# Performer attention: one head per matmul on TensorE's two column halves in the weighted sums of values

### What does this kernel compute?

```python
def softmax_kernel_features(data, proj, is_query):          # proj: 44 x 16
    data_dash = einsum('bhnd,md->bhnm', data / sqrt(sqrt(d)), proj)
    diag_data = sum(data**2, -1, keepdims=True) * 0.5 / sqrt(d)
    stab = max(data_dash, -1) if is_query else max(data_dash)
    return ratio * (exp(data_dash - diag_data - stab) + EPS)
q1, k1 = features of q, features of k
kv   = einsum('bhnm,bhnd->bhmd', k1, v)                      # 44 x 16 per head
ksum = sum(k1, axis=2)                                       # 44 per head
z    = 1 / einsum('bhnm,bhm->bhn', q1, ksum)
out  = einsum('bhnm,bhmd->bhnd', q1, kv) * z
return out @ W_proj + b_proj
```

### What was edited?

A weighted sum takes one head: 44 feature columns and a column of ones are held, and 34 value columns (17 weighted, 17 unweighted) are streamed. Even heads write partitions 0 to 44 of the bank and odd heads partitions 64 to 108. A tile has twelve matmuls instead of six. No result belongs to a wrong head, so the masks go, and copies take their place. The features of two heads stand 64 partitions apart from then on, in the kept sums, in the EPS matmul and in the turned query features (108 columns instead of 88); the rows between are zeroed once by GpSimd at the start.

```diff
-    PW, HV = 2 * M + 1, HD + 1
-    W34, VW = 2 * HV, 4 * HV
+    PW, HV = 64 + M + 1, HD + 1
+    FR, W34 = 64 + M, 2 * HV
+    HALVES = ((0, 0), (1, 64))
...
-        e = sb("e", [R, RING, PAIRS, PW])
-        v1 = sb("v1", [R, RING, PAIRS, VW])
-        raw = sb("raw", [PW, 2, PAIRS, VW])
-        kvo = sb("kvo", [2 * M, B, PAIRS, W34])
-        vso = sb("vso", [2 * M, B, PAIRS, W34])
+        e = sb("e", [R, RING, H, M + 1])
+        v1 = sb("v1", [R, RING, H, 2, HV])
+        raw = sb("raw", [PW, 2, PAIRS, 2, HV])
+        kvo = sb("kvo", [FR, B, PAIRS, W34])
+        vso = sb("vso", [FR, B, PAIRS, W34])
...
+                for i, a in enumerate((raw, kvo, vso)):
+                    pool.memset(a[:], 0.0).then_inc(filled, 1)
+                    pool.wait_ge(filled, 4 + i)
...
-                        dve.tensor_tensor(kvo[:, b], raw[0:2 * M, b % 2, :, 0:W34],
-                                          own34[:].unsqueeze(1).broadcast_to([2 * M, PAIRS, W34]), ALU.mult).then_inc(kvown, 1)
+                        for a, o in HALVES:
+                            ins = dve.tensor_copy(kvo[o:o + M, b, :, a * HV:(a + 1) * HV], raw[o:o + M, b % 2, :, 0, :])
+                        ins.then_inc(kvown, 1)
...
-                        dve.tensor_tensor(vso[:, b], PS[0:2 * M, VB + b % 2, 0:PAIRS * W34].rearrange("p (j x) -> p j x", x=W34),
-                                          own34[:].unsqueeze(1).broadcast_to([2 * M, PAIRS, W34]), ALU.mult).then_inc(vsown, 1)
+                        for a, o in HALVES:
+                            ins = dve.tensor_copy(vso[o:o + M, b, :, a * HV:(a + 1) * HV],
+                                                  PS[o:o + M, VB + b % 2, 0:PAIRS * HV].rearrange("p (j x) -> p j x", x=HV))
+                        ins.then_inc(vsown, 1)
...
-                        act.activation(raw[:, b % 2], PS[0:PW, VB + b % 2, 0:PAIRS * VW].rearrange("p (j x) -> p j x", x=VW), ACT.Copy) \
-                           .then_inc(rawc, 1)
+                        for a, o in HALVES:
+                            ins = act.activation(raw[o:o + M + 1, b % 2].rearrange("p j a d -> p (j a d)"),
+                                                 PS[o:o + M + 1, VB + b % 2, 0:PAIRS * W34], ACT.Copy)
+                        ins.then_inc(rawc, 1)
...
                         for j in range(PAIRS):
-                            ins = pe.matmul(PS[0:PW, VB + b % 2, j * VW:(j + 1) * VW], e[0:r, u % RING, j, :], v1[0:r, u % RING, j, :],
-                                            start=t == 0 and j == 0, stop=t == T - 1, skip_group_check=True)
+                            for a, o in HALVES:
+                                h = 2 * j + a
+                                ins = pe.matmul(PS[o:o + M + 1, VB + b % 2, j * W34:(j + 1) * W34], e[0:r, u % RING, h, :],
+                                                v1[0:r, u % RING, h].rearrange("p a d -> p (a d)"),
+                                                start=t == 0 and j == 0, stop=t == T - 1, skip_group_check=True)
                         ins.then_inc(kvacc, 1)
...
-                        pe.matmul(PS[0:2 * M, VB + b % 2, 0:PAIRS * W34], epsrow[:], raw[:, b % 2, :, W34:VW], start=True, stop=True) \
+                        pe.matmul(PS[0:FR, VB + b % 2, 0:PAIRS * HV], epsrow[:], raw[:, b % 2, :, 1, :], start=True, stop=True) \
...
-                            ins = pe.transpose(PS[0:2 * M, TB + j // 3, j % 3 * R:(j % 3 + 1) * R],
-                                               f[:, u % 4, j * 2 * M:(j + 1) * 2 * M], ident[0:R, 0:R])
+                            ins = pe.transpose(PS[0:FR, TB + j // 3, j % 3 * R:(j % 3 + 1) * R],
+                                               f[:, u % 4, j * 128:j * 128 + FR], ident[0:R, 0:R])
```

More of the change, by code:

```diff
@@ L177, in early_weights @@
     pf.bp = sb(pf_ctx, "pf_bp", [R, D])
-    pf.own34 = sb(pf_ctx, "pf_own34", [2 * M, 2 * (HD + 1)])
-    pf.epsrow = sb(pf_ctx, "pf_epsrow", [2 * M + 1, 2 * M])
+    pf.epsrow = sb(pf_ctx, "pf_epsrow", [64 + M + 1, 64 + M])
     pf.eps = sb(pf_ctx, "pf_eps", [128, 1])
@@ L224, in patch_tokens @@
         wT = sb("wT", [C, 2, KC, NC, 2 * PC])
-        own = sb("own", [2 * M, 2])
         projT = sb("projT", [128, KP, D])
@@ L365, in _ @@
                                    base=0, pattern=[[-1, R]], channel_multiplier=1)
-                pool.memset(own[:], 1.0).then_inc(owned, 1)
                 pool.memset(pf.epsrow[:], 0.0).then_inc(owned, 1)
                 pool.memset(pf.eps[:], 1e-4)
[L369 to L375, removed]
+                pool.wait_ge(owned, 1)
+                for o in (0, 64):
+                    pool.affine_select(out=pf.epsrow[:, o:o + M], in_=pf.epsrow[:, o:o + M], compare_op=ALU.not_equal, fill=1e-4,
+                                       base=-o - M, pattern=[[0, M]], channel_multiplier=1)
                 pool.wait_ge(varied, 1)
@@ L443, in _ @@
                 place(dve, NG3 - 1)
-                dve.wait_ge(owned, 4)
-                dve.tensor_copy(pf.own34[:].rearrange("p (a d) -> p a d", d=HV), own[:].unsqueeze(2).broadcast_to([2 * M, 2, HV]))
             @block.tensor
@@ L571, in performer @@
     TB, NB, RB = 4, 6, 7
-    PW, HV = 2 * M + 1, HD + 1
-    W34, VW = 2 * HV, 4 * HV
-    wK, wQ, wp, bp, own34, epsrow, eps = k.pf.wK, k.pf.wQ, k.pf.wp, k.pf.bp, k.pf.own34, k.pf.epsrow, k.pf.eps
+    PW, HV = 64 + M + 1, HD + 1
+    FR, W34 = 64 + M, 2 * HV
+    HALVES = ((0, 0), (1, 64))
+    wK, wQ, wp, bp, epsrow, eps = k.pf.wK, k.pf.wQ, k.pf.wp, k.pf.bp, k.pf.epsrow, k.pf.eps
     spill = nc.dram_tensor("pf_spill", (B, PC, NC * NP), F32, kind="Internal").ap()
@@ L595, in performer @@
         w = wz[0:R]
-        e = sb("e", [R, RING, PAIRS, PW])
-        v1 = sb("v1", [R, RING, PAIRS, VW])
-        raw = sb("raw", [PW, 2, PAIRS, VW])
-        kvo = sb("kvo", [2 * M, B, PAIRS, W34])
-        vso = sb("vso", [2 * M, B, PAIRS, W34])
-        kvn = sb("kvn", [2 * M, 2, PAIRS * 2 * HD])
-        kvd = sb("kvd", [2 * M, 2, PAIRS * 2 * HD])
+        e = sb("e", [R, RING, H, M + 1])
[3 more added lines that the diff above has]
+        vso = sb("vso", [FR, B, PAIRS, W34])
+        kvn = sb("kvn", [FR, 2, PAIRS * 2 * HD])
+        kvd = sb("kvd", [FR, 2, PAIRS * 2 * HD])
         warm = sb("warm", [128, 16])
@@ L606, in performer @@
         dq = sb("dq", [R, 2, H])
-        f = e[:].rearrange("p r j m -> p (r j m)")[:, 0:4 * H * M].rearrange("p (i n) -> p i n", i=4)
-        fT = sb("fT", [2 * M, 2, PAIRS, R])
+        f = e[:].rearrange("p r h m -> p (r h m)")[:, 0:4 * H * 64].rearrange("p (i n) -> p i n", i=4)
+        fT = sb("fT", [FR, 2, PAIRS, R])
         z = wz[:].rearrange("p b t h -> p (b t h)")[:, 0:3 * R]
@@ L700, in _ @@
                 pool.wait_ge(powed, 1)
-                pool.memset(e[:, :, :, 2 * M:PW], 1.0).then_inc(filled, 1)
+                pool.memset(e[:, :, :, M:M + 1], 1.0).then_inc(filled, 1)
                 pool.wait_ge(filled, 2)
-                pool.memset(v1[:, :, :, W34:VW], 1.0).then_inc(filled, 1)
+                pool.memset(v1[:, :, :, 1, :], 1.0).then_inc(filled, 1)
                 pool.wait_ge(filled, 3)
+                for i, a in enumerate((raw, kvo, vso)):
+                    pool.memset(a[:], 0.0).then_inc(filled, 1)
+                    pool.wait_ge(filled, 4 + i)
                 for b in range(B + 2):
@@ L727, in sums @@
                 def sums(t, i):
-                    return parts(t, i)[:, :, :, HD:HV].broadcast_to([2 * M, PAIRS, 2, HD])
+                    return parts(t, i)[:, :, :, HD:HV].broadcast_to([FR, PAIRS, 2, HD])
                 def spread_raw(i):
@@ L732, in spread_raw @@
                         pool.wait_ge(num, (T * (i - 1) + 1) // 2)
-                    pool.tensor_scalar(pairs(kvn, i), parts(kvo, i)[:, :, :, 0:HD], scale[0:2 * M, i:i + 1], None, ALU.mult)
-                    pool.tensor_scalar(pairs(kvd, i), sums(kvo, i), scale[0:2 * M, i:i + 1], None, ALU.mult).then_inc(kvscaled, 1)
+                    pool.tensor_scalar(pairs(kvn, i), parts(kvo, i)[:, :, :, 0:HD], scale[0:FR, i:i + 1], None, ALU.mult)
+                    pool.tensor_scalar(pairs(kvd, i), sums(kvo, i), scale[0:FR, i:i + 1], None, ALU.mult).then_inc(kvscaled, 1)
                 def spread_eps(i):
@@ L795, in weigh @@
                         vv = v1[:, u % RING]
[L796 to L799, removed]
+                        dve.tensor_tensor(vv[:, :, 0, :], vv[:, :, 1, :],
+                                          w[:, u // T, u % T].unsqueeze(2).broadcast_to([R, H, HV]), ALU.mult) \
                            .then_inc(weighted, 1)
@@ L847, in _ @@
                         dve.wait_ge(rawc, b + 1)
-                        dve.tensor_tensor(kvo[:, b], raw[0:2 * M, b % 2, :, 0:W34],
-                                          own34[:].unsqueeze(1).broadcast_to([2 * M, PAIRS, W34]), ALU.mult).then_inc(kvown, 1)
+                        if b == 0:
+                            dve.wait_ge(filled, 6)
```

(33 more changed lines are left out.)

### What did one profiled run look like?

How to read it: one execution, slowest core, us unless ns; L and a number is a source line. 1 busy time by engine, 2 the same in 40 slices (tenths; PEclk the granted TensorE clock), 3 DMA queues, 4 the chain that set the end, 5 groups by cost and what they waited for, 6 DMA issues and landing times. The chain is left out here.

```text
span 4401.3 us, 198101 instructions
## 1 busy us (share of the span) xinstructions
PE 4211.0 (96%) x86686; PEld 3265.8 (74%) x86686; DVE 2527.7 (57%) x7242; ACT 2184.8 (50%) x5035; POOL 1707.9 (39%) x2793
## 2 busy tenths in 40 slices
PE   6999998999989999999999999999999999999998
PEld 4666666767657777777777777777777777899998
DVE  5766886676646655555565556655665554432332
ACT  3443443555536655555555555555555553213444
POOL 2223344767743333333333333333333331001555
PEclk8999998999999999999999999999999999999999
DMA  4112110000000000000000000000000001332333
GB/s 114 24 24 55 40 40 7 1 2 1 1 14 4 16 4 16 23 16 4 15 16 16 4 16 16 16 4 16 16 12 8 16 16 39 75 90 60 64 66 54
DMA packets 122896, 114.53 MB, mean 26 GB/s; under 512 B 64001, under 2 KB 110595, under 8 KB 122043
## 3 DMA queue, kind: packets, MB, share of 16 engines
q1 hardware_dynamic: 94646, 66.47, 6.4%
q0 software_dynamic: 16768, 23.59, 2.9%
q10 hardware_dynamic: 10628, 11.80, 1.2%
HBM read 59.89 MB, written 41.48 MB: 23 GB/s over the span
## 5 line engine op out<-in xcount | busy, mean ns | idle before, releaser
L2254 PE MATMUL PS<-th_kT,th_qg 64*61 64x274 f32 (+1 forms) x21120 | 1440.2, 393 | 9.2 <-issue 6.2
L1949 POOL TENSOR_TENSOR th_qg<-th_qT,w_th_th 128x180 f32<-128x180 f32 x1760 | 849.5, 505 | 1359.2 <-PE PS L2254 1349.1
L2145 ACT ACTIVATE th_P<-PS 119x600 f32<-119x600 f32 x880 | 649.0, 738 | 845.3 <-PE PS L2240 844.9
L2254 PEld LDWEIGHTS PS<-th_kT,th_qg 64*61 64x61 f32 (+1 forms) x21120 | 828.1, 132 | 235.9 <-issue 32.7
L2063 DVE TENSOR_REDUCE th_nmx<-PS 125x1 f32<-125x548 f32 x880 | 639.6, 727 | 622.8 <-PE PS L2254 621.9
L2240 PEld LDWEIGHTS PS<-th_mixn,th_P 61*55 61x55 f32 x35200 | 655.4, 125 | 191.0 <-issue 71.7
L2240 PE MATMUL PS<-th_mixn,th_P 61*55 61x60 f32 x35200 | 688.3, 214 | 52.8 <-issue 44.9
L2155 ACT ACTIVATE th_P<-PS,th_nb 125x548 f32<-125x548 f32 x880 | 622.4, 707 | 109.9 <-DVE th_nb L2066 109.6
L1382 POOL TENSOR_SCALAR ga_P<-ga_P,ga_rw 110x110 f32<-110x110 f32 (+4 forms) x240 | 264.9, 1115 | 160.6 <-DVE ga_rw L1550 159.8
L2279 PE MATMUL PS<-th_P,th_v 119*32 119x90 f32 (+1 forms) x11520 | 253.9, 244 | 7.1 <-issue 6.1
L2066 DVE TENSOR_SCALAR th_nb<-th_nmx,w_th_b 125x1 f32<-125x1 f32 x880 | 240.1, 273 | 32.2
(11 more groups left out here) (366 smaller groups left out, 6351.3 us busy)
## 6 DMA issues: line engine op xcount, KB each, us to landing
pf_xT<-pf_spill SPq DMA_DIRECT2D x32, 412.5 KB, 5.3
ex_tokens<-th_xn SPq DMA_DIRECT2D x124, 82.5 KB
pf_spill<-pf_xT SPq DMA_DIRECT2D x16, 412.5 KB, 3.7
ex_turned<-th_rT SPq DMA_DIRECT2D x16, 412.5 KB, 3.4
ex_x<-ex_turned SPq DMA_DIRECT2D x32, 206.2 KB, 4.1
out_h<-X SPq DMA_DIRECT2D x16, 330.0 KB
ex_w<-in_L_ffn_W ACTq DMA_DIRECT2D x18, 288.0 KB
ex_w<-in_L_ffn_W ACTq DMA_DIRECT2D x8, 576.0 KB
```

The lines of the kernel that those rows point to most:

```text
L1949: ins = pool.tensor_tensor(qg[:, m % SB, :, 64 * s:64 * s + HQ].rearrange("p c (h n) -> p c h n", n=QH), qT[:, im % 2, :, at + s * QH:at + ...
L2145: act.activation(P2[:, :, :, at * QT:(at + 1) * QT].rearrange("p t h (s n) -> p s (t h) n", s=2), PS[0:PK, MB:MB + 2, 0:VO].rearrange("p s ...
L2254: ins = pe.matmul(PS[o:w, bank + a, 0:HK], qg[s, p, c, o:w], kT[s, im % 2, c, :], start=c == 0, stop=c == NC - 1)
```

### What were the times without the change?

| | us |
|---|---|
| median of 3 runs (4411.24 to 4413.79) | 4411.56 |
| the profiled execution's own time | 4403.09 |
| its span in the trace | 4401.3 |
| PE busy / DVE busy / ACT busy / POOL busy | 4211.0 / 2527.7 / 2184.8 / 1707.9 |
| L1027 PE (keys), 960 instructions, busy | 195.6 |
| L1040 PE (weighted sums), 768 + 192 instructions, busy | 66.9 + 17.8 |
| L1015 PE (turned keys), 240 instructions, busy | 32.0 |
| L1057 PE (EPS term), 32 instructions, busy | 8.5 |
| L1083 PE (turned query features), 480 instructions, busy | 60.5 |

### What was predicted before the run?

TensorE, busy 248.9 of 250 us, was taken to bound the key walk. Sums saving 24 us, EPS saving 2.5 and transposes losing 2 gave about 24.5 us less: 4387 us, range 4370 to 4409.

### Did it help?

New time over old: 0.9951, so close to no change.

| | before | after |
|---|---|---|
| median, us | 4412.24 (4411.24 to 4413.79, 4 runs) | 4389.95 (4384.77 to 4395.04, 4 runs) |
| ratio to before | | 0.9951, 95% interval 0.9936 to 0.9966 |
| span of the profiled execution, us | 4401.3 | 4388.7 |
| first query matmul, us | 376.7 | 357.5 |
| last matmul of the query walk, us | 713.2 | 688.9 |

The kernel became 22.3 us faster; 4387 us had been forecast. The block that the change touches ends 24.3 us earlier in the profile. The code behind it took between 3688 and 3708 us in the profiles of this study, so a single span says less than the stages do.

What follows compares the result with a forecast made beforehand.

Steps and rivals of the forecast that it cites:

- TensorE bounds the key walk: Key walk: TensorE is busy 248.9 of 250 us, so whatever the weighted sums gain or lose there moves the end.
- An instruction falls from 85 to an estimated 30 ns: Weighted sums in the key walk: 24 instructions a tile at 30 ns take 0.72 us instead of 1.02; 80 tiles save 24 us.
- the upper end of the range, 4409 us: Whole kernel: the time if a weighted-sum instruction costs 43 ns, scaled by held columns from 61 ns on column halves.
- The strongest way to the other side: Weighted sums: about 57 ns an instruction, 0.35 us more a tile, near 4439 us; slower by over 0.2% had chance 0.08.
- The EPS term: EPS pair of 0.53 us: streams half as much, 0.15 us less for each of 16 images, 2.5 us saved.
- The wider query transposes: Query transposes: held columns grow from 88 to 108, about 0.025 us more a tile, 2 us lost.
- The copies and the zeroing: Copies in two halves and zeroing at the start: they fit into slack of the other engines, at no cost.
- the small terms: Outside the weighted sums: 2.5 us saved on the EPS pair and 2 us lost on the query transposes.

### Why was the prediction right, and where some of its steps were not?

The main cause of the gain is that TensorE's two column halves work side by side. The weighted sums of a tile fell from 0.94 to 0.57 us in the key walk, which TensorE bounds (248.9 of 250 us busy before). Over 80 tiles that is 29.6 us. With the same instructions all on one half a tile took 1.08 us, more than before. The kernel kept 22.3 us of the 29.6: 4412.24 to 4389.95 us.

- *TensorE bounds the key walk, so that its saving moves the end.* Right for the kernel before. A key step of two tiles went from 7.37 to 6.63 us, by just what the sums had saved. In the changed kernel other engines held some steps up, as told below.
- *An instruction falls from 85 to an estimated 30 ns, between 24 seen on column quarters and 43 scaled from another line on column halves.* Right in kind and mis-sized at both ends, by 7 and by 6 ns: the prediction divided a duration that holds the end of the last instruction, and measured from start to next start it was 78, and became 23.8. As a tile has twice as many now, the saving was put at 24 us and is 29.6. The 43 came from a line read in the same way, at 61 ns; by single starts two of its instructions come every 94 ns. And 43 ns don't give the upper end of the range, 4409 us: 24 of them are 1.03 us a tile, no gain at all. The single starts show the halves at work: on one half they lie 42 or 43 ns apart, and with halves alternating two start 6 ns apart and the next two 43 ns after the first. With all heads on one half an instruction takes 45 ns, with halves alternating 23.8, a factor of 1.9. The Trainium skill, TensorEngine Tiling (Array Packing), Theoretical Speedup, gives up to 2 times where a dimension is at most 64; this agrees.
- *Where the cost lay before* was not settled in the prediction. With half the streamed columns left out of the old kernel in four of five tiles its steps stayed at 7.34 and 7.37 us. So it was not streaming that had been paid for. Narrower instructions are no gain by themselves either: 24 at 45 ns on one half are 1.08 us a tile, more than the 0.94 of before. Nor are the new ones limited by streaming their 34 columns: two side by side start every 43 ns with 34 streamed, every 59 ns with 68, and every 94 ns in a later attention block's sums with 110 (64 held). From 68 to 110 a column costs 0.83 ns, from 34 to 68 only 0.47. What sets the 43 ns, and the 79 ns between two starts of the old kernel at 34 columns as at 68, was not tested.
- *The strongest way to the other side: about 57 ns an instruction on a half, however little it holds and streams.* It did not come. It would have needed the halves not to overlap; alone on one half an instruction took 45 ns. The order matters, however: with the six even heads first and then the six odd ones it took 36 ns, and the kernel stood at 0.9983 of before.
- *The EPS term saves 2.5 us.* Wrong: a step with that matmul is 0.37 us longer before and after, though half as many columns are streamed.
- *The wider query transposes cost 2 us.* Wrong: 60.5 us busy before, 60.3 after.
- *The copies and the zeroing fit into slack of the other engines.* This is the step that failed. For the named work it held, but the slack of GpSimd was read from its busy time, 54 of 250 us. Between a reduction over partitions and plain operations it has 6 and 7 us without a record for each image. Its image took 17.0 us on average in the changed kernel, TensorE's 16.95, so GpSimd no longer had time over. In the key walk VectorE waited 24.1 us for its reductions, 9.7 before. The last one started 6.4 us after its input; in a version where no plain operation stood ahead of it, it started after 0.1 us. Steps were held up, TensorE waited up to 3.89 us at the end of the key walk, and the first query matmul came 19.2 us earlier instead of 29.6, in a second run of the same kernel 12.7. With the bias adds of GpSimd moved out of the key walk all steps stood at 6.63 and 7.00 us, and the first query matmul came 6 to 12 us earlier; in the kernel before the same move gained 0.7 us. With those adds on VectorE and the last wait filled with spare matmuls it came at 346.8 us, 29.9 us earlier than before: the whole saving.
- *The end of the key walk also lost clock,* which no step of the prediction had. The granted clock averaged 0.57 over 12 us there, and 1.00 in the kernel before. In a version with the bias adds on VectorE, where a wait of 1.9 us was left, five spare matmuls in that wait kept the clock at 1.00 through the sums, and 144 sums took 3.34 instead of 5.74 us. The wait is not the whole cause: with 68 columns streamed by the new sums the clock stayed at 1.00 through waits of 1.19 and 1.75 us, and with 34 streamed by the old ones it was at 0.50 for 20 us after a wait of 0.44 us. What decides it stays open.

So the forecast of 4387 us was right in its mechanism, and as close as this in part by luck, because terms cancelled: the sums saved 5.6 us more than was put down, the small terms netted nothing instead of 0.5 us, and some 10 us (17 in the second run) were lost to GpSimd, to a wait of 1.6 us on VectorE (0.4 before) and to the clock, in part made up by a query walk that came out 5 us shorter in that profile (336.5 to 331.4 us; in its last 54 us the granted clock was 0.85 before and 0.97 after, and why it differed was not tried; in the kernel before with 34 columns streamed this walk took 332.8 us, so it need not be the change's doing). The stages behind vary by up to 20 us between profiles, so the last few microseconds can't be put down to a term.

A version that ends these walks earlier followed: with the bias added by VectorE, tile by tile in the key walk, the kernel stands at 0.9934 (0.9913 to 0.9955) and 0.9919 (0.9902 to 0.9936) of the kernel before in two runs, against 0.9951 and 0.995 for the change alone. The intervals of the two versions overlap, so the whole kernel is not shown to be faster than with the change alone; in the traces its query walk ends 5 to 16 us earlier (680.5 and 683.6 us against 688.9 and 696.3).

### What carries over to other kernels?

When an engine that bounds a stage is made faster, look at the period of every other engine in that stage from one repeat to the next, not at its busy share: an engine with 22% busy can be the next limit if time without records stands between its operations. Matmuls that fill at most 64 columns were worth splitting over the two column halves here when issued in turn (24 ns an instruction, 78 before for twice the heads), and not worth narrowing without that (45 ns). Before work is moved out of a stage, ask what it meets in the next one: 16 adds of 2.2 us that were nearly free in the key walk of the kernel before cost 1.8 us each in the query walk.

### What did the runs show of the hardware?

- In the key walks before and after, GpSimd spent 5.7 to 6.1 us (once 7.4) without a record ahead of a reduction over partitions that followed plain operations, and 6.7 to 7.6 us behind it ahead of the next plain operation, every time they alternated. Where no plain operation stood between two reductions, the second started 0.1 us after its input (338.90 plus 0.15 to 339.15 us, with the bias on VectorE) and took 0.35 us. The Trainium skill, GPSIMD Engine Reference, Instruction dispatch, tells of some 6 us for loading a kernel's code at its first call, with no visible instruction; the first of the two gaps agrees in size, but it comes with each alternation here, and that code is loaded in it was not tested.
- On one column half, f32 sums with 45 columns held and 34 streamed started 42 or 43 ns apart. On both halves in turn two started 6 ns apart, and the next two 43 ns after the first. With six heads on one half and then six on the other the halves overlapped only around the change of half.
- After waits of 1.6 to 2.0 us among sums of 34 streamed columns the granted clock went to half (1.2 of 2.4 GHz), in the version with the bias on VectorE for all of 340 to 352 us, though TensorE was busy for 10.59 of these 12 us. With the wait filled by spare matmuls it stayed at full through the sums. It stayed at full as well in the kernel before, whose longest wait there was 0.6 us, and with 68 columns streamed on the halves at waits of 1.19 and 1.75 us; in the kernel before with 34 columns streamed it fell after 0.44 us.
- One operation of VectorE with two inputs in SBUF (0.36 us) took 2.40 us while a GpSimd add of 2.20 us ran (172.54 and 172.51 us in the kernel before). The adds in the query walk cost more than their waits on TensorE show, and how much of it is this was not measured.
